# Two layers of attention and experts: all head pairs of batch 0 before batch 1, and batch 1's in-between work laid among batch 0's expert units

## The edit

Attention takes all 8 pairs of batch 0 and then all 8 of batch 1, in two shorter loops with iterations 5 to 8 unrolled between them. Norm and transpose of groups 0 and 1 that follow an attention are laid beside iterations 14 and 15; those of groups 2 and 3 at its start go into the first iteration. The expert layer runs 18 units for batch 0 (unrolled) and then 18 for batch 1 (partly a loop), each half with its own gate; hooks named `beside` put other work behind a unit: in the first half of the first expert layer the norm, MLP, second norm and transposes of batch 1, in its second half the norm and transposes of batch 0 for attention b; in the first half of the second expert layer the norm and transposes of batch 1. At the start, x of batch 1 is loaded after the attention's weights. Buffers move to make room.

```diff
@@ Attention.pe (act, dve and sp in the same way)
-                with e.Fori(0, 6) as j:
-                    self.pe_iteration(e, 2 * j + 1, j, 1)
-                    self.pe_iteration(e, 2 * j + 2, j + 1, 0)
-                self.pe_iteration(e, 13, 6, 1)
-                self.pe_iteration(e, 14, 7, 0, feed=False)
+                for b in range(B):
+                    with e.Fori(0, 2) as j:
+                        for k in (1, 2):
+                            self.pe_iteration(e, 8 * b + 2 * j + k, 2 * j + k, b, k % 2)
+                    if b == 0:
+                        for n in (5, 6, 7, 8):
+                            self.pe_iteration(e, n, n % PAIRS, n // PAIRS)
+                self.pe_iteration(e, 13, 5, 1)
+                self.pe_iteration(e, 14, 6, 1, feed=False)
                 self.pe_iteration(e, 15, 7, 1, last=True, feed=False)
...
@@ Moe: units of one half (pe; act and dve in the same way)
+            UNITS = 2 * NE
+            NK = 2 * UNITS
+            LOOP = (2, 7)
...
+            def experts(self, e, half, expert):
+                if half == 0:
+                    for ex in range(NE):
+                        expert(e, half, ex)
+                    return
+                for ex in range(self.LOOP[0]):
+                    expert(e, half, ex)
+                with e.Fori(*self.LOOP) as ex:
+                    expert(e, half, ex)
+                for ex in range(self.LOOP[1], NE):
+                    expert(e, half, ex)
...
+            def pe_expert(self, e, half, ex):
+                for c in range(2):
+                    if c == 0:
+                        self.pe_up(e, half, ex, 1)
+                    elif not at(ex, NE - 1):
+                        self.pe_up(e, half, ex + 1, 0)
+                    elif half == 0:
+                        self.pe_up(e, 1, 0, 0)
+                    self.pe_down(e, half, ex, c)
+                    self.hook(e, "pe", half, ex, c)
...
+            def dve_expert(self, e, half, ex):
+                for c in range(2):
+                    if c == 0:
+                        self.dve_split(e, half, ex, 1)
+                    elif not at(ex, NE - 1):
+                        self.dve_split(e, half, ex + 1, 0)
+                    elif half == 0:
+                        self.dve_split(e, 1, 0, 0)
+                    self.dve_combine(e, half, ex, c)
+                    self.hook(e, "dve", half, ex, c)
...
@@ work laid beside the start of attention a, the end of an attention, and the expert units
+        attn_a.between["act", 4] = together(act_norm_a, act_for_v)
+        attn_a.between["act", 7] = act_norm2_a
+        attn_a.between["dve", 4] = together(dve_stats_a, dve_for_v, dve_norm_a)
+        attn_a.between["dve", 6] = dve_norm2_a
...
+        for attn, norm, turn in ((attn_a, norm_m, turn_m), (attn_b, norm_f2, turn_f2)):
+            attn.beside["dve", 14, 6] = together(dve_stats(norm, (0, 1)), dve_norms(norm, (0, 1)))
+            attn.beside["act", 14, 6] = act_roots(norm, (0, 1))
+            attn.beside["pe", 15, 6] = pe_turns(turn, (0,))
+            attn.beside["pe", 15, 7] = pe_turns(turn, (1,))
...
+        for moe in (moe1, moe2):
+            for half in range(2):
+                k = (0, 12)[half]
+                moe.beside["pe", 0, k] = lambda e, moe=moe, half=half: moe.pe_gate(e, half)
+                moe.beside["dve", 0, k] = lambda e, moe=moe, half=half: moe.dve_gate(e, half)
+                moe.beside["act", 0, k + 1] = lambda e, moe=moe, half=half: moe.act_gate(e, half)
+                moe.beside["dve", 0, k + 1] = lambda e, moe=moe, half=half: moe.dve_gate_weights(e, half)
+
+        moe1.beside["dve", 0, 2] = dve_stats(norm_m, (2, 3))
+        moe1.beside["act", 0, 2] = act_roots(norm_m, (2, 3))
+        moe1.beside["dve", 0, 3] = together(dve_norms(norm_m, (2, 3)), each(mlp.dve_h, (2, 3)))
+        moe1.beside["pe", 0, 4] = pe_turns(turn_m, (2, 3))
+        moe1.beside["act", 0, 4] = act_turns(turn_m, (2, 3))
+        moe1.beside["pe", 0, 5] = lambda e: mlp.pe_up(e, 2)
+        moe1.beside["act", 0, 5] = lambda e: mlp.act(e, 2)
+        moe1.beside["pe", 0, 6] = lambda e: mlp.pe_up(e, 3)
+        moe1.beside["act", 0, 6] = lambda e: mlp.act(e, 3)
+        moe1.beside["pe", 0, 7] = each(mlp.pe_down, (2, 3))
+        moe1.beside["dve", 0, 8] = together(each(mlp.dve_down, (2, 3)), dve_stats(norm_f1, (2, 3)))
+        moe1.beside["act", 0, 8] = act_roots(norm_f1, (2, 3))
+        moe1.beside["dve", 0, 9] = dve_norms(norm_f1, (2, 3))
+        moe1.beside["pe", 0, 10] = pe_turns(turn_f1, (2, 3))
+        moe1.beside["act", 0, 10] = act_turns(turn_f1, (2, 3))
+        moe1.beside["dve", 0, 11] = dve_turns(turn_f1, (2, 3))
+
+        moe1.beside["dve", 1, 0] = dve_stats(norm_b, (0, 1))
+        moe1.beside["act", 1, 0] = act_roots(norm_b, (0, 1))
+        moe1.beside["dve", 1, 1] = dve_norms(norm_b, (0, 1))
+        moe1.beside["pe", 1, 2] = pe_turns(turn_b, (0, 1))
...
@@ tensor, between attention a and the experts, and between attention b and the experts
-            turn_m.pe(pe, 0)
-            turn_m.pe(pe, 1)
-            attn_a.pe_last_sums(pe)
             mlp.pe_up(pe, 0)
             mlp.pe_up(pe, 1)
-            turn_m.pe(pe, 2)
-            attn_a.pe_last_y(pe)
-            mlp.pe_up(pe, 2)
+            attn_a.pe_last_sums(pe)
             mlp.pe_down(pe, 0)
             mlp.pe_down(pe, 1)
-            turn_m.pe(pe, 3)
-            mlp.pe_down(pe, 2)
+            attn_a.pe_last_y(pe)
             turn_f1.pe(pe, 0)
-            mlp.pe_up(pe, 3)
-            mlp.pe_down(pe, 3)
             turn_f1.pe(pe, 1)
...
-            moe1.pe(pe, after)
+            moe1.pe(pe)
             attn_b.pe(pe)
 
-            turn_f2.pe(pe, 0)
-            turn_f2.pe(pe, 1)
-            pe.wait_ge(turn_f2.lo, 1)
-            pe.wait_ge(attn_b.y_added, 2 * NIT - 1)
-            moe2.pe_up(pe, 0, 0, True)
             attn_b.pe_last_sums(pe)
...
```

More of the change, by code:

```diff
@@ L180, in __init__, with tile, out @@
                     self.done2 = sem(name + "_norm_done2")
-            def out(self):
-                return self.dst if self.twice is None else self.twice
+            def tile(self, i):
+                return self.dst(i) if callable(self.dst) else self.dst[:, i, :]
+            def out(self, i):
+                return self.tile(i) if self.twice is None else self.twice[:, i, :]
             def tile_done(self, i):
@@ L271, in pe @@
                     e.wait_ge(*self.norm.tile_done(4 * g + i))
-                    last = nc.tensor.transpose(ps[:, self.banks[g], P * i:P * i + P], self.norm.out()[:, 4 * g + i, :], ident[:])
+                    last = nc.tensor.transpose(ps[:, self.banks[g], P * i:P * i + P], self.norm.out(4 * g + i), ident[:])
                 last.then_inc(self.full, 1)
@@ L394, in pe_last_y, with pe_iteration @@
                 self.pe_y(e, 2 * NIT - 1, 1, PAIRS - 1)
-            def pe_iteration(self, e, n, p, b, first=False, last=False, feed=True):
+            def pe_iteration(self, e, n, p, b, q=None, first=False, last=False, feed=True):
+                q = n % 2 if q is None else q
+                (p0, b0), (p1, b1), (p2, b2) = (self.place(n, p, b, k) for k in (-1, 1, 2))
                 for s in range(STEPS):
-                    self.pe_scores(e, n, b, s, first)
+                    self.pe_scores(e, n, q, s, first)
                     if s == 2:
@@ L450, in pe_iteration @@
                     if s == 5:
+                        if first:
+                            e.wait_ge(self.turn.f32, self.turn.number(2, self.turn.n - 1) + 1)
                         self.pe_sums(e, 2 * n, 0)
+                    if isinstance(n, int) and ("pe", n, s) in self.beside:
+                        self.beside["pe", n, s](e)
                     if last and s == 7:
@@ L454, in pe_iteration, with in_ring, pe_scores @@
                         self.pe_y(e, 2 * n, 0, p)
-            def pe_scores(self, e, n, b, s, first):
-                hb = heads[b]
+            def in_ring(self, n, s):
+                return s in self.IN_RING and not at(n, 0)
+            def pe_scores(self, e, n, q, s, first):
+                hb = heads[q]
                 rows = HD + 3 if self.masked else HD + 1
@@ L582, in act @@
                 self.act_iteration(e, 0, 0, 0, first=True)
[L583 to L587, removed]
+                for b in range(B):
+                    with e.Fori(0, 2) as j:
+                        for k in (1, 2):
+                            self.act_iteration(e, 8 * b + 2 * j + k, 2 * j + k, b, k % 2)
+                    if b == 0:
+                        for n in (5, 6, 7, 8):
+                            self.act_iteration(e, n, n % PAIRS, n // PAIRS)
+                self.act_iteration(e, 13, 5, 1)
+                self.act_iteration(e, 14, 6, 1, feed=False)
                 self.act_iteration(e, 15, 7, 1, last=True, feed=False)
@@ L601, in act_prologue, with act_turn, dve_turn, act_iteration @@
```

(166 more changed lines are left out.)

678 lines of the change are left out of this document (280 added, 398 removed).

## What the kernel has to compute

```python
def attn_a(x, ...):                      # 16 heads of 64, own scales and offsets for q, k, v, m
    q, k, v = (heads(_ln(x, s, b) @ W + bias) for each of q, k, v)
    p = softmax(q @ k.T / sqrt(128) + mask)
    h = concat(p @ v) @ Wo + bo + x
    y = _ln(h, lnm_s, lnm_b)
    return gelu(y @ W1 + b1) @ W2 + b2 + h
def ffn(x, ...):                         # 8 experts of 512, the best 2 of each token, and a shared one
    top_w, top_i = top_k(x @ gate_w + gate_b, 2)
    combine = sum(softmax(top_w) * one_hot(top_i))
    out = sum over e of combine[:, e] * (gelu(x @ w1[e] + b1[e]) @ w2[e] + b2[e])
    return out + gelu(x @ ws1 + bs1) @ ws2 + bs2
x = x + attn_a(_layernorm(x), ...)
x = x + ffn(_layernorm(x), ...)
x = x + attn_b(_layernorm(x), ...)       # attention as above, one projection input, no MLP, no mask
x = x + ffn(_layernorm(x), ...)          # the same weights again
```

## Baseline

| | |
|---|---|
| time, median of 3 | 1997.06 us (1992.84 to 1999.53) |
| the profiled execution: time, span | 1995.36 us, 1993.3 us |
| TensorE (PE) matmul busy | 1887.6 us, 95% of the span, 12032 matmuls |
| VectorE (DVE) busy | 1439.5 us, 72% |
| ScalarE (ACT) busy | 1239.3 us, 62% |
| GpSimd (POOL) busy | 1093.5 us, 55% |
| chain that ended last, by engine | PE 87%, DVE 6%, ACT 4%, issue 2% |

### Its profile

One profiled execution on the slowest core, in us unless ns is written; L12 is line 12 of the kernel. 1 busy time (PEld: TensorE's weight loads), 2 busy tenths in 40 slices (PEclk: granted clock), 3 DMA queues, 4 the chain that ended last, 5 costly groups with the idle time before them and its releaser, 6 DMA issues.

```text
span 1993.3 us, 38374 instructions
## 1 busy us (share of the span) xinstructions
PE 1887.6 (95%) x12032; PEld 844.6 (42%) x12032; DVE 1439.5 (72%) x3214; ACT 1239.3 (62%) x2010; POOL 1093.5 (55%) x460
## 2 busy tenths in 40 slices
PE   4799999999999987999988999999999999889999
PEld 1233333333333334666643333333333333356666
DVE  7466676676676888888875767766766766588886
ACT  5677666677667656444466676666776666544445
POOL 0577787877787781000005877888878888700000
PEclk7899999999999998999988999999999999989999
DMA  4111211111211211000001112211112111000000
GB/s 138 32 33 34 62 32 32 32 32 33 62 32 33 53 54 55 2 0 0 0 22 43 33 33 49 46 32 32 32 32 61 34 32 33 1 1 1 0 0 22
DMA packets 36357, 64.04 MB, mean 32 GB/s; under 512 B 6072, under 2 KB 17720, under 8 KB 36290
## 3 DMA queue, kind: packets, MB, share of 16 engines
q1 hardware_dynamic: 36290, 63.19, 13.5%
HBM read 11.66 MB, written 1.05 MB: 6 GB/s over the span
## 4 chain that ended last, share of the span: by engine, by line
PE 87%; DVE 6%; ACT 4%; issue 2%; DMA 0%; SPq 0%; POOL 0%; DVEq 0%; ACTq 0%; POOLq 0%
PE ps L558 23%; PE ps L486 12%; PE ps L487 10%; PE ps L515 7%; PE ps L1090 4%; PE ps L1091 3%; PE ps L1092 3%; PE ps L1072 3%; PE ps L574 3%; PE ps L1074 3%; PE ps L1073 3%; PE ps L567 3%; PE ps L1095 2%; PE ps L533 1%; PE ps L535 1%
## 5 line engine op out<-in xcount | busy, mean ns | idle before, releaser
L898 POOL TENSOR_TENSOR acc<-acc,pt 128x1024 f32<-128x1024 f32 x384 | 934.4, 2433 | 249.8 <-ACT pt L657 233.1
L657 ACT ACTIVATE pt<-ps 128x512 f32<-128x512 f32 x1024 | 530.1, 607 | 311.2 <-PE ps L487 306.5
L558 PE MATMUL ps<-pt,vb 128*64 128x512 f32 x2048 | 499.4, 608 | 6.2 <-ACT pt L657 6.2
L486 PE MATMUL ps<-heads 128*128 128x512 f16 x1024 | 393.9, 385 | 7.9 <-DVE mxp L840 6.7
L487 PE MATMUL ps<-heads 67*128 67x512 f16 (+1 forms) x1024 | 391.2, 382 | 0.0
L840 DVE CUSTOM_DVE_ANT_0 mabs<-ps,mabs 128x512 f16<-128x512 f32 x512 | 332.6, 686 | 69.2 <-ACT mabs L665 69.2
L1151 ACT ACTIVATE pt<-ps,now_b 128x512 f32<-128x512 f32 x288 | 189.5, 691 | 216.3 <-PE ps L1074 216.3
L665 ACT ACTIVATE mabs<-ps 128x1024 f16<-128x1024 f32 x256 | 264.8, 1034 | 64.7 <-PE ps L515 54.7
L861 DVE RECIPROCAL att<-ps 128x128 f32<-128x128 f32 x256 | 225.5, 923 | 31.1 <-PE ps L567 27.5
L486 PEld LDWEIGHTS ps<-heads 128*128 128x128 f16 x1024 | 100.4, 98 | 336.6 <-issue 150.2
L558 PEld LDWEIGHTS ps<-pt,vb 128*64 128x64 f32 x2048 | 124.6, 136 | 253.2 <-issue 179.8
(11 more groups left out here) (145 smaller groups left out, 2476.5 us busy)
## 6 DMA issues: line engine op xcount, KB each, us to landing
heads<-pair SPq DMA_DIRECT2D x160, 256.0 KB, 4.7
heads<-qh SPq DMA_DIRECT2D x32, 256.0 KB, 4.7
stage<-in_fw SPq DMA_DIRECT2D x16, 256.0 KB, 3.5
heads<-mrow SPq DMA_DIRECT2D x128, 1.0 KB
x<-in_x SPq DMA_DIRECT2D x4, 256.0 KB, 3.1
acc<-in_wa SPq DMA_DIRECT2D x2, 512.0 KB, 5.8
acc<-in_wb SPq DMA_DIRECT2D x2, 512.0 KB, 3.9
out<-x SPq DMA_DIRECT2D x4, 256.0 KB, 2.3
```

The source lines that it names most:

```text
L486: nc.tensor.matmul(o, hb[:, h, KA, keys], hb[:, h, QA, queries], start=True, stop=False)
L558: last = nc.tensor.matmul(ps[HD * h:HD * h + HD, 4, :], vb[b][:, kt, HD * h:HD * h + HD], pt[:, u % 4, h, :], start=(kt == 0), stop=(kt == ...
L657: nc.scalar.activation(pt[:, u % 4, h, :], ps[:, 2 * (u % 2) + h, :], ACT.Exp, scale=self.scale).then_inc(self.probs, 1)
L898: nc.gpsimd.tensor_tensor(acc[:, c], one, pt[:, u % 4], ALU.add).then_inc(self.summed, 1)
```

## A guess before measuring

TensorE was taken to bound the long stages, with idle time at the start and three transitions. Terms of -26, -6, -6, -3 and +8 us sum to -33, giving 1964 us, range 1946 to 1984.

## On the chip

Change in run time: +0.4%.

The changed kernel takes 2002.72 us (2000.94 to 2005.21), the kernel before 1994.64 us beside it: ratio 1.004, 95% interval 1.0029 to 1.0052. It is slower by 8 us, where 33 us less were forecast. The profiled execution's span is 1999.3 us, 5.9 us more than before.

The account below looks back on a forecast made before the run.

Parts of the forecast that it names:

- The start: Before the first scores: ScalarE no longer makes batch 1's three normalised inputs ahead of them, -6 us.
- The transition out of attention a: Attention a to experts: first split about 34 us earlier, about 8 us of work returning among units, -26 us.
- The expert units: First expert layer: about 8 us of batch 1's work returns to TensorE; VectorE's norm bursts make it wait, +8 us.
- Into attention b: Transition from experts to attention b: batch 0's input is ready before the last expert unit, -6 us.
- Out of attention b: Transition behind attention b: groups 0 and 1 ready earlier, but first up-projection stands behind the last sums, -3 us.

## Looking back

### Why the prediction was wrong

**The main cause of the measured outcome.** The order by batch moves work without removing waits, and two of its placements cost more than all it saves. From iteration 13 of attention a to the last GELU of the first expert layer TensorE is busy 378.5 us before and 378.8 us after; its idle time goes from 27.9 to 31.2 us. With the norm of batch 1 put back ahead of the first score estimates the ratio to the kernel before falls from 1.0040 to 1.0001; with batch 0's two additions put back behind the last normalisation too, it is 0.9983 (0.9969 to 0.9996). These two placements make the change slower; without them it is worth 0.2%, where 33 us of 1997 were forecast. Even with both put back that stretch takes 405.7 us against 406.3 before, and over the whole span TensorE is without work for 105.9 us against 105.7.

**The start: forecast -6, measured +3.0 us.** The step that failed: that ScalarE has less to do ahead of the first scores. It has, but the norm of batch 1 was moved from before the first score estimates into the middle of these seven estimates, where VectorE's maxima and ScalarE's absolute values pace TensorE. TensorE stands idle 7.9 and 4.7 us there. With this norm put back, iteration 1 starts 6.0 us earlier than in the changed kernel, and 3.0 us earlier than in the kernel before.

**The transition out of attention a: the first split was to come 34 us earlier, and came 12 us earlier, counted from iteration 13.** The step that failed: that behind the last normalisation, 54 us ahead of the first split, only batch 0's MLP additions, second norm and transpose are left. This is the largest miss, and it has two halves of some 11 us.

The chain was misread: the normalisation at 740.64 us in the kernel before, from which the forecast counted to the first split of an expert's result, is not the last one but that of the half before it (timelines of VectorE, kernel before, then changed kernel):

```profile
740.57 3.38 DVE L861 RECIPROCAL att<-ps 128x128 f32<-128x128 f32 x4
761.88 3.38 DVE L861 RECIPROCAL att<-ps 128x128 f32<-128x128 f32 x4
```

```profile
771.42 3.39 DVE L906 RECIPROCAL att<-ps 128x128 f32<-128x128 f32 x4 [3.33 <-PE ps L600]
```

From the true last one to the first split it was 32.8 us before and is 16.7 us after. The last sums and their normalisation still come behind the one counted from, and the queues of TensorE and VectorE hold batch 0 behind them: its MLP result reaches x on VectorE only at 775.5 us. So the stretch from the normalisation counted from shrank by 23, not by 34 us.

The other half is VectorE work brought ahead into attention: counted from iteration 13, that normalisation comes 10.9 us later. Batch 0's norm moved from iteration 15 to iteration 14, in front of the maxima for the last scores, and ScalarE leaves the EXPs for two table loads and the statistics (timeline of ScalarE in iteration 14 of the changed kernel: start, us, line, idle before):

```profile
703.85 1.02 ACT L709 ACTIVATE mabs<-ps 128x1024 f16<-128x1024 f32 x1 [0.59 <-PE ps L548]
704.89 1.28 ACT L216 ACT_TABLE_LOAD   x1
710.46 0.20 ACT L216 ACTIVATE std<-var 128x4 f32<-128x4 f32 x1 [4.29 <-DVE var L212]
711.85 0.20 ACT L216 ACTIVATE std<-var 128x4 f32<-128x4 f32 x1 [1.18 <-DVE var L212]
712.07 1.28 ACT L701 ACT_TABLE_LOAD   x1
713.37 2.07 ACT L701 ACTIVATE pt<-ps 128x512 f32<-128x512 f32 x4
```

TensorE was idle for 4.7 us, from 709.8 to 714.5 us, and its granted clock was at the lower level, 0.50, from about 711 to 721 us (windows of the changed kernel):

```profile
701.00:711.00 10.00, 6.99 (x36) 2.70 (x34) 9.93 (x23) 4.58 (x7) 6.32 (x3) 0.99 0.08 16
711.00:721.00 10.00, 6.12 (x16) 1.51 (x17) 7.55 (x24) 4.68 (x8) 5.02 (x2) 0.50 0.29 91
```

With the square roots alone left out, iterations 14 and 15 together took as long as in the changed kernel (85.0 for 85.3 us): VectorE's norm held the scores in ScalarE's stead. With the whole norm left out they took 6.3 us less, and the stretch from iteration 13 to the first GELU 7.1 us less; the additions below add 4.4 us, and the two together are about the 10.9. The kernel before has the same norm beside iteration 15 and idles there too: in iterations 14 and 15 TensorE was idle for 9.8 us in attention a and 4.2 in attention b, and is for 7.5 and 5.2 us now. So moving the norm removed little of the waiting.

Batch 0's additions to x moved under GpSimd's last sums, where an operation with two inputs in SBUF is four times as long (groups of VectorE in the changed kernel, 735 to 760 us and then 764 to 800 us):

```profile
L1360 DVE SCALAR_TENSOR_TENSOR w2l<-stage,w2h 128x512 f16<-128x512 f32 x2 | 5.7, 2846 | 0.0
L1040 DVE TENSOR_TENSOR x<-x,xn 128x512 f32<-128x512 f32 x2 | 5.6, 2843 | 0.0
```

```profile
L1360 DVE SCALAR_TENSOR_TENSOR w2l<-stage,w2h 128x512 f16<-128x512 f32 x1 | 0.7, 682 | 0.0
```

Put back behind the sums, they took 0.69 us, and the first GELU came 4.4 us earlier, counted from iteration 15. The Trainium skill says in "SBUF — State Buffer", section "Who interferes with whom", that VectorE and GpSimd share one port pair under an exclusive lock; the trace agrees: 2.84 us beside additions of GpSimd of 2.4 us, 0.68 us without them.

**The expert units: forecast +16, measured +15.4 us.** The sum was right, the reason for half of it was not. Forecast were 8 us of batch 1's work that returns to TensorE and 8 us of waits, because VectorE's norms are longer than the time that a unit leaves it; measured are 10.6 us of work and 4.9 us of waits. In the first expert layer TensorE waits for VectorE's splits and for GELU (waits of the changed kernel, 787 to 1032 us; the same two took 4.9 and 2.1 us before):

```profile
PE ps L1163 <- DVE heads L1293: 7.7, 6, 1.8
PE ps L1145 <- ACT pt L1217: 2.8, 2, 1.5
```

Table loads went from 24 to 32 in the whole kernel. With the square roots left out, and with them ScalarE's table loads and its waits for the statistics, this layer took 238.3 instead of 245.6 us: VectorE was as busy as with them (212.2 for 212.3 us), and TensorE's idle time fell from 10.6 to 3.8 us, below the 5.8 us of the kernel before. So the added waits come with ScalarE's square roots, not from the length of VectorE's norms, and that +16 came out was luck. The Trainium skill, "ScalarE: Activation LUTs", section "What ACT_TABLE_LOAD costs", gives 1283 ns and a drain of 1380 ns for a switch; the trace shows the 1.28 us, and around the load at 712.07 us no drain: the operations on either side stand 0.02 us off.

**The rest.** Into attention b -2.4 us for -6: from the last GELU to the first EXP it is 4.5 us less (34.9 to 30.5), but iteration 0 of attention b, which now holds work of batch 1, takes longer, 49.1 us instead of 47.0. It took 49.1 us in the changed kernel's profile at a granted clock of 1.00 throughout, and 51.7 to 52.2 us in those of all six experiments (clock 0.94 where the start was put back); there the whole stretch took 82.4 to 83.0 us against 82.0 before, so a gain is not shown. This difference of some 2.6 us may also account for the 2.2 us between the profile's +5.9 and the 8.1 of the medians. Out of attention b -1.1 for -3: small, of the right sign. The unrolled iterations of attention a take 0.1 us more each than those in its loops (42.8 for 42.7). Iterations 10 and 11 of attention a took 0.9 us more each, save in the run with the weights split earlier; why stays open.

### What to carry to other kernels

Before work is moved out of a transition, ask whether the waiting there comes from that work or from a chain that stays, and find the last link of that chain in the trace, not one that looks like it. Work that is laid beside a busy stage goes into an in-order queue: check what TensorE needs next from that queue, and what the operation costs there (a port shared with GpSimd, a table load, a wait for another engine), not what it cost where it stood. Then take the pieces back one at a time: here two small placements decided the sign. Do this for a term that came out right as well: the waits between the units were put down to VectorE's norms, and came with ScalarE's square roots.

### What the runs showed of the hardware

In the run without square roots, VectorE operations with one input tile in SBUF took longer, too, beside GpSimd's additions, which stood from 1696.84 to 1701.62 us: the 128x4 TENSOR_SCALAR that adds epsilon, at 1698.05 us, took 1.17 us instead of 0.17, and the four normalisations from 1699.34 us took 3.14 us; the next four, from 1702.60 us, took 1.11. That GpSimd is the cause is read from this overlap and was not tested.

In iteration 14 of attention a TensorE's granted clock was at the lower of its two levels for about 10 us, beginning 1.1 us into the 4.7 us gap, so the work behind the gap ran slower as well. With the norm left out, where no gap there is longer than 1.8 us, the lower level came too, but for less long (0.79 on average from 707 to 715 us); how much of the 10 us the gap costs was not measured apart.
